# Retrieval of the last eight token tiles with a cyclic matrix folded twice

## The diff under test

The cyclic product of 512 features is folded once more, into sums and differences of quarters. The retrieval of a tile then has two cyclic-sum products of 256 columns (strip gq), two for the difference (strip gn), and the four negacyclic ones of 512 columns as before. VectorE folds the input once more (three operations more at most per tile, one of them in place), and after the retrieval it puts the two quarters together: a copy of one out of PSUM, then a sum and a difference into the bank ps, from which the residual is added. The bank ps therefore belongs to this work until the last tile is through. Two strips are made in place of one.

```diff
@@ retrieve_folded (TensorE)
             for a in range(ND):
-                g, off, lo = (GP, 384 - 128 * a, 0) if a < 4 else (GM, 896 - 128 * a, 512)
-                i = e.matmul(PC[:, lo:lo + 512], ZT[ch][:, 512 * a + 128 * j:512 * a + 128 * j + 128],
-                             g[:, off:off + 512], start=(a % 4 == 0), stop=(a % 4 == 3))
+                if a < 4:
+                    g, off, lo, n = GN if a > 1 else GQ, 128 - 128 * (a % 2), 256 * (a // 2), 256
+                else:
+                    g, off, lo, n = GM, 896 - 128 * a, 512, 512
+                i = e.matmul(PC[:, lo:lo + n], ZT[ch][:, 512 * a + 128 * j:512 * a + 128 * j + 128],
+                             g[:, off:off + n], start=(a in (0, 2, 4)), stop=(a in (1, 3, 7)))
@@ fold (VectorE)
-            e.tensor_tensor(dst[:, 0:512], src[:, 0:512], src[:, 512:1024], ALU.add)
-            e.tensor_tensor(dst[:, 512:1024], src[:, 0:512], src[:, 512:1024], ALU.subtract).then_inc(*folded.up(t))
+            e.tensor_tensor(dst[:, 512:1024], src[:, 0:512], src[:, 512:1024], ALU.subtract).then_inc(*fold_half.up(t, 0))
+            e.wait_ge(*fold_half[t, 0])
+            e.tensor_tensor(src[:, 0:512], src[:, 0:512], src[:, 512:1024], ALU.add).then_inc(*fold_half.up(t, 1))
+            e.wait_ge(*fold_half[t, 1])
+            e.tensor_tensor(dst[:, 0:256], src[:, 0:256], src[:, 256:512], ALU.add)
+            e.tensor_tensor(dst[:, 256:512], src[:, 0:256], src[:, 256:512], ALU.subtract).then_inc(*folded.up(t))
@@ strip_fold (VectorE)
-            e.wait_ge(*a_const["gp"])
-            e.tensor_copy(GP[:, 0:384], GP[:, 512:896]).then_inc(*fold_strip.up("gp"))
+            e.wait_ge(*fold_strip["diff"])
+            e.tensor_tensor(G32[:, 0:256], G2[:, 0:256], G2[:, 256:512], ALU.add).then_inc(*fold_strip.up("sum4"))
+            e.tensor_tensor(G32[:, 256:512], G2[:, 0:256], G2[:, 256:512], ALU.subtract).then_inc(*fold_strip.up("diff4"))
+            e.wait_ge(*a_const["gq"])
+            e.tensor_copy(GQ[:, 0:128], GQ[:, 256:384]).then_inc(*fold_strip.up("gq"))
+            e.wait_ge(*a_const["gn"])
+            e.tensor_scalar(GN[:, 0:128], GN[:, 256:384], -1.0, None, ALU.mult).then_inc(*fold_strip.up("gn"))
@@ v_folded (VectorE)
+            e.tensor_copy(QB[:], PC[:, 256:512]).then_inc(*quarter.up(t, 0))
+            e.wait_ge(*quarter[t, 0])
+            e.tensor_tensor(PS[:, 0:256], PC[:, 0:256], QB[:], ALU.add)
+            e.tensor_tensor(PS[:, 256:512], PC[:, 0:256], QB[:], ALU.subtract).then_inc(*quarter.up(t, 1))
+            e.wait_ge(*quarter[t, 1])
             for i, lo in enumerate((0, 512)):
-                e.scalar_tensor_tensor(v[:, lo:lo + 512], X[t][:, lo:lo + 512], r1, PC[:, 0:512],
+                e.scalar_tensor_tensor(v[:, lo:lo + 512], X[t][:, lo:lo + 512], r1, PS[:, 0:512],
                                        ALU.mult, ALU.add).then_inc(*v_half.up(t, i))
@@ first use of the bank ps in the pairs (TensorE; the same on ScalarE)
-        free.update(pc=v_done[15, 1], pc1=v_done[15, 1], ps=zt_v[3, 5],
+        free.update(pc=v_done[15, 1], pc1=v_done[15, 1], ps=v_done[15, 1],
@@ scalar_program
-        e.wait_ge(*fold_strip["sum"])
-        e.activation(GP[:, 384:896], G2[:, 0:512], AF.Identity, bias=0.0, scale=HG[:]).then_inc(*a_const.up("gp"))
+        e.wait_ge(*fold_strip["sum4"])
+        e.activation(GQ[:, 128:384], G32[:, 0:256], AF.Identity, bias=0.0, scale=QG[:]).then_inc(*a_const.up("gq"))
+        e.wait_ge(*fold_strip["diff4"])
+        e.activation(GN[:, 128:384], G32[:, 256:512], AF.Identity, bias=0.0, scale=QG[:]).then_inc(*a_const.up("gn"))
```

More of the change, by code:

```diff
@@ L136, in program @@
     S8B = col("s8b", 8)
-    Z, NHF, ONCE, HG = col("z", 1), col("nhf", 1), col("once", 1), col("hg", 1)
+    Z, NHF, ONCE, HG, QG = col("z", 1), col("nhf", 1), col("once", 1), col("hg", 1), col("qg", 1)
     R1, NB1 = col("r1"), col("nb1")
@@ L156, in program @@
     G32, _ = sbuf("g32", 1024, F32, 4096, WDOFF + 5 * 8192)
-    GP, _ = sbuf("gp", 896, BF16, 1792, WDOFF + 5 * 8192 + 4096)
+    QB, _ = sbuf("qb", 256, F32, 1024, GOFF)
+    GQ, _ = sbuf("gq", 384, BF16, 768, WDOFF + 5 * 8192 + 4096)
+    GN, _ = sbuf("gn", 384, BF16, 768, WDOFF + 5 * 8192 + 4096 + 896)
     GM, _ = sbuf("gm", 896, BF16, 1792, WDOFF + 5 * 8192 + 4096 + 1792)
@@ L221, in program @@
     v_const, bn_done, stat_done, zt_v, s8_done, v_half = (sig(n) for n in ("vconst", "bn", "stat", "ztv", "s8", "vhalf"))
-    v_done, x1_done, x2t_v, folded, fold_strip = (sig(n) for n in ("v", "x1", "x2tv", "fold", "gfold"))
+    v_done, x1_done, x2t_v, folded, fold_strip, fold_half, quarter = (
+        sig(n) for n in ("v", "x1", "x2tv", "fold", "gfold", "hfold", "quarter"))
     h_done, token_sum, part_done, fin_done = (sig(n) for n in ("h", "tsum", "part", "fin"))
@@ L244, in program @@
     ring = ["pc", "pc1", "ps", "pa0", "pa1", "pb0", "pb1"]
-    last = {"pc": v_done[15, 1], "pc1": v_done[15, 1], "ps": zt_v[3, 5], "pa0": silu_done[30], "pa1": h_done[30],
+    last = {"pc": v_done[15, 1], "pc1": v_done[15, 1], "ps": v_done[15, 1], "pa0": silu_done[30], "pa1": h_done[30],
             "pb0": silu_done[31], "pb1": h_done[31]}
@@ L369, in retrieve_folded @@
             if t == 8:
-                e.wait_ge(*fold_strip["gp"])
+                e.wait_ge(*fold_strip["gq"])
+                e.wait_ge(*fold_strip["gn"])
                 e.wait_ge(*fold_strip["gm"])
             for a in range(ND):
-                g, off, lo = (GP, 384 - 128 * a, 0) if a < 4 else (GM, 896 - 128 * a, 512)
-                i = e.matmul(PC[:, lo:lo + 512], ZT[ch][:, 512 * a + 128 * j:512 * a + 128 * j + 128],
-                             g[:, off:off + 512], start=(a % 4 == 0), stop=(a % 4 == 3))
+                if a < 4:
[4 more added lines that the diff above has]
+                             g[:, off:off + n], start=(a in (0, 2, 4)), stop=(a in (1, 3, 7)))
             i.then_inc(*retrieved.up(t, 1))
@@ L768, in vector_program @@
         e.wait_ge(*s8_done["diff"])
-        e.tensor_copy(S8[:], S8B[:]).then_inc(*s8_done.up("folded"))
+        e.tensor_tensor(S8[:, 0:2], S8B[:, 0:2], S8B[:, 2:4], ALU.add)
+        e.tensor_tensor(S8[:, 2:4], S8B[:, 0:2], S8B[:, 2:4], ALU.subtract)
+        e.tensor_copy(S8[:, 4:8], S8B[:, 4:8]).then_inc(*s8_done.up("folded"))
         x1_add(3)
@@ L1146, in scalar_program @@
         silu(3)
-        e.wait_ge(*p_const["hg"])
-        e.wait_ge(*fold_strip["sum"])
-        e.activation(GP[:, 384:896], G2[:, 0:512], AF.Identity, bias=0.0, scale=HG[:]).then_inc(*a_const.up("gp"))
+        e.wait_ge(*p_const["qg"])
+        e.wait_ge(*fold_strip["sum4"])
+        e.activation(GQ[:, 128:384], G32[:, 0:256], AF.Identity, bias=0.0, scale=QG[:]).then_inc(*a_const.up("gq"))
+        e.wait_ge(*fold_strip["diff4"])
+        e.activation(GN[:, 128:384], G32[:, 256:512], AF.Identity, bias=0.0, scale=QG[:]).then_inc(*a_const.up("gn"))
         e.wait_ge(*fold_strip["diff"])
@@ L1210, in pair @@
                 else:
-                    e.wait_ge(*(c_done[0, 3, "c", 0] if hf else zt_v[3, 5]))
+                    e.wait_ge(*(c_done[0, 3, "c", 0] if hf else v_done[15, 1]))
                 copy("u2", m, U2[m][:], b)
@@ L1423, in gpsimd_program @@
         e.tensor_scalar(HG[:], SCA[:, 1:2], 0.5, None, ALU.mult).then_inc(*p_const.up("hg"))
+        e.tensor_scalar(QG[:], SCA[:, 1:2], 0.25, None, ALU.mult).then_inc(*p_const.up("qg"))
         load_w(4)
```

## What the kernel has to compute

```python
def attn(x, bind_key, unbind_key, gate, decay):        # x: (8, 2048, 1024)
    bound = circ_conv(x, bind_key)                     # irfft(rfft(x) * rfft(key))
    d = sigmoid(decay)
    hologram = einsum('ts,bsd->btd', d ** (t - s) for t >= s, bound)
    return x + gate * circ_corr(hologram, unbind_key)  # irfft(rfft(h) * conj(rfft(key)))

x = x + layernorm(attn(layernorm(x)))
x = x + layernorm(ffn(layernorm(x)))   # ffn: (silu(x wg^T) * (x wu^T)) wd^T, hidden size 3072
```

## Baseline

| | |
|---|---|
| median of 3 runs | 554.98 us |
| the profiled execution | 555.21 us |
| its span on the slowest core | 553.7 us (all cores 550.2 to 553.7) |
| TensorE busy | 531.2 us, 96% of the span |
| VectorE, GpSimd, ScalarE busy | 61%, 56%, 43% |
| granted TensorE clock | 0.994 to 0.997 on the eight cores |

### Profiler output for the unedited kernel

The page is one execution under the profiler, slowest core; times in us unless marked ns, Lnnn a source line. Parts: engine busy times, 40 slices in busy tenths (PEclk is TensorE's granted clock), DMA queues, the critical chain, the costliest instruction groups (busy, mean ns, idle before and its releaser), DMA issues.

```text
span 553.7 us, 9125 instructions; the slowest of 8 cores (550.2 to 553.7 us)
## 1 busy us (share of the span) xinstructions
PE 531.2 (96%) x2592; PEld 244.9 (44%) x2592; DVE 340.0 (61%) x563; ACT 235.7 (43%) x365; POOL 308.7 (56%) x464
## 2 busy tenths in 40 slices
PE   8799999999999899999999998999999999999994
PEld 3344444444454444444444443444444444444442
DVE  3988746766787354689668656445544447345665
ACT  3667762136532556552123234554544455112321
POOL 3577774247545569920114599997788880011332
PEclk9999999999999999999999999999999999999998
DMA  7986518287996558444018758644445510621112
GB/s 216 333 203 177 153 43 144 41 132 161 184 185 139 88 128 166 76 78 153 0 78 173 186 114 153 120 94 77 77 77 94 101 36 1 187 117 77 76 56 97
DMA packets 26128, 66.33 MB, mean 120 GB/s; under 512 B 2272, under 2 KB 12128, under 8 KB 25312
## 3 DMA queue, kind: packets, MB, share of 16 engines
q0 software_dynamic: 8544, 31.46, 34.3%
q1 hardware_dynamic: 17104, 34.09, 18.1%
q10 hardware_dynamic: 432, 0.20, 0.1%
HBM read 80.42 MB, written 16.78 MB: 176 GB/s over the span
## 4 chain that ended last, share of the span: by engine, by line
PE 66%; POOL 11%; issue 7%; DVE 7%; DMA 4%; ACT 3%; DVEq 0%; POOLq 0%; ACTq 0%; SPq 0%
PE pa L496 10%; PE pb L496 9%; PE pc L496 9%; PE pa L554 7%; PE pb L554 6%; PE pa L402 4%; PE pb L402 4%; PE psc L496 4%; PE pc L554 4%; PE psc L554 3%; POOL r L1288 3%; DMA xsp<-x 2%; DMA out<-xr 2%; PE pb L408 2%; POOL r L1284 1%
## 5 line engine op out<-in xcount | busy, mean ns | idle before, releaser
L1284 POOL TENSOR_SCALAR r<-mv 128x1 f32<-128x1 f32 x32 | 11.3, 354 | 145.0 <-DVE mv L941 125.9
L402 PE MATMUL pa<-x2t,wgu 128*128 128x512 f16 x256 | 59.3, 379 | 0.0
L402 PE MATMUL pb<-x2t,wgu 128*128 128x512 f16 x256 | 58.8, 379 | 0.0
L1288 POOL TENSOR_TENSOR r<-r,nhf 128x1 f32<-128x1 f32 x64 | 41.1, 642 | 9.5
L402 PEld LDWEIGHTS pb<-x2t,wgu 128*128 128x128 f16 x256 | 24.5, 98 | 27.7
L402 PEld LDWEIGHTS pa<-x2t,wgu 128*128 128x128 f16 x256 | 24.5, 98 | 27.4
L832 DVE SCALAR_TENSOR_TENSOR hall<-sil,pa 128x512 f16<-128x512 f16 x9 | 6.2, 688 | 46.4 <-PE pa L496 46.4
L496 PE MATMUL pb<-x2n,wp 128*128 128x512 f16 x120 | 30.8, 379 | 0.0
L1063 ACT ACTIVATE x2s<-x,nb,r 128x1024 f16<-128x1024 f32 x16 | 19.9, 1241 | 21.9 <-POOL nb L1284 21.9
L1374 POOL TENSOR_TENSOR ws<-ws,wp 128x512 f16<-128x512 f16 x22 | 26.7, 1212 | 3.2
L1372 POOL TENSOR_TENSOR ws<-wp 128x512 f16<-128x512 f16 x22 | 25.7, 1166 | 1.4 <-PE pc L496 1.3
(11 more groups left out here) (314 smaller groups left out, 1241.0 us busy)
## 6 DMA issues: line engine op xcount, KB each, us to landing
wp<-wgu POOLq DMA_DIRECT2D x22, 512.0 KB, 8.3
x<-xin SPq DMA_DIRECT2D x16, 512.0 KB, 8.4
xsp<-x SPq DMA_DIRECT2D x16, 512.0 KB, 5.7
wgu<-wgu POOLq DMA_DIRECT2D x16, 512.0 KB, 7.9
wd<-wdt POOLq DMA_DIRECT2D x6, 1024.0 KB, 16.5
xr<-xsp SPq DMA_DIRECT2D x12, 512.0 KB, 7.3
out<-xr SPq DMA_DIRECT2D x11, 512.0 KB, 2.6
wa<-wgu POOLq DMA_DIRECT2D x8, 512.0 KB, 11.3
```

The source lines that it names most:

```text
L402: i = e.matmul(ten[:, 512 * half:512 * half + 512], WGU[wslot(f)][:, 1024 * half + 128 * d:1024 * half + 128 * d + 128], X2T[:, 1024 * d + ...
L1288: e.tensor_tensor(dst[:, t:t + 1], dst[:, t:t + 1], NHF[:], ALU.pow).then_inc(*rows.up(name, t))
```

## Measured

Slower: a run takes 1.3% more time than it did.

The changed kernel takes 563.85 us in the median (561.84 to 581.86, 5 runs). One run, 581.86 us, lies far off because two cores ran it at a lower granted clock (0.942, against about 0.99 on the others), and is left out of the ratio. The ratio to the kernel before is 1.0129, with a 95% interval of 1.0104 to 1.0153. It is slower by about 1.3%, or 7 us: 554.98 x 1.0129 = 562.1 us.

A forecast was written before the change was run, and what follows sets the result against it. TensorE was taken to set the pace: of 3.4 us saved, some 0.9, 1.7 and 0.8 us return as waits and the last tile's end takes most of the rest, giving 555.0 us, between 553.0 and 556.9 us.

The forecast's parts named there:

- the scan of tile 8: Scan of tile 8, just after the last fold before it, at about 92 us: a wait of about 0.9 us.
- the turn of tile 12: Turn already waiting 1.72 us for x2s: its wait grows by 1.2 us and 0.43 us; some 1.7 us return.
- the weight sums: GpSimd's row chain ends 1.2 us later; weight sums, ending at 217.6 and needed at 218.0 us, cost about 0.75 us.
- the end of the last tile: Last tile's additions end at 198.97 us, pairs need banks at 200.22 us: delay uses up that slack and the time won.
- TensorE sets the pace where the change acts: Where the change acts, TensorE is busy 96% of the span; between 110 and 200 us only one wait matters.
- The saving of 3.4 us: Cyclic products of a tile: 0.43 instead of 0.86 us; eight tiles give 3.4 us less TensorE work.
- The detour of 1.2 us per tile: VectorE after the retrieval: copy, sum and difference of 256 columns, about 0.35 us each, with handovers 1.2 us per tile.
- The fold, longer by 0.7 us: VectorE's fold of the input grows from two operations of 0.42 us by some 0.7 us.
- The pairs: Pairs need their banks at 200.22 us; the last tile's delay uses up the slack before that and the time won.

## Review

### Why the prediction was wrong

The prediction was 555.0 us (553.0 to 556.9), no change to speak of; the ratio of 1.0129 makes it 562.1 us. It credited TensorE with 3.4 us, gave 0.9, 1.7 and 0.8 us of it back as waits at the scan of tile 8, at the turn of tile 12 and for the weight sums, and let the end of the last tile take the rest.

The step that failed is its first one, that TensorE sets the pace where the change acts. The main cause of the 7 us is that in the second half of the stage (from the retrieval of tile 12) the in-order work of VectorE, GpSimd and ScalarE from a tile's retrieval to its turn sets it. Time taken from TensorE turns mostly into waits there, and the VectorE work that the change adds lengthens just that chain. On core 5 TensorE's new waits up to the first pair come to 5.8 us, and the granted clock, which falls after the longest of them, costs another 1.7 us, against 3.4 us of products saved. Four kernels, as ratios to the kernel before, show what the added work costs:

| narrow products with | ratio (95%) | in us |
|---|---|---|
| no added work per tile on VectorE | 0.9995 (0.9985 to 1.0004) | 554.7 |
| the longer fold only | 1.0026 (1.0010 to 1.0042) | 556.4 |
| the putting together of the quarters (the detour) only | 1.0059 (1.0037 to 1.0081) | 558.3 |
| both: the change | 1.0129 (1.0104 to 1.0153) | 562.1 |

Point by point:

- **The saving of 3.4 us, put on the path because TensorE is busy 96% of the span.** The size was right as work: a tile's four narrow products take 0.43 us where the wide ones took 0.86 us. The step that failed is that it would reach the end: with the narrow products alone the kernel took 554.7 us, no measurable gain. From the first scan product of tile 8 to the retrieval of tile 12 that kernel is faster by 1.6 us, as four tiles at 0.43 us say; from there to the first pair by only 33.85 - 33.50 = 0.35 us on core 5. TensorE comes 2.4 us sooner to the turn of tile 12, and x2s only 1.1 us: the wait grows from 1.72 to 3.08 us. On five of eight cores the clock fell after that wait, and there the second half is 1.0 to 2.5 us slower than before (200.95 - 164.61 = 36.3 us on core 7, the slowest). On the average of the eight cores of the profiled execution the 3.4 us go as follows: 1.4 us into the longer wait, 1.15 us into the clock, and 0.6 us are lost behind the first pair, which was not traced; next to nothing is left. So the chain took the saving in part directly and in part through the clock; the narrow products alone with that wait filled were not run, so what they would bring at full clock stays open. The share of busy time was an average; the wait of 1.72 us in the stage itself was the sign that TensorE was already ahead.
- **The detour of 1.2 us per tile.** It measured 1.39 us. I had taken half of 0.69 us for 256 columns, 0.35 us; the copy takes 0.42 us, so half the columns take more than half the time. The Trainium skill's page VectorE: DVE Perf Modes (the section on the TRN2 errata) has a part that does not shrink with the columns: 120 + columns cycles at 0.96 GHz from PSUM to SBUF, by which 256 columns would be an estimated 0.39 us; the trace's 0.42 us agrees roughly.
- **The fold, longer by 0.7 us.** It measured 1.54 against 0.76 us, so 0.78 us. The wait at the scan of tile 8 was forecast as 0.9 us and was 1.0 us. Overlooked were the same wait at the scan of tile 12 (1.2 us) and the turn of tile 9 (1.0 us). With one addition alone each of these two is at most 0.4 us. A likely reason, not tested by itself: before the change VectorE waited 1.1 us for the products of each of tiles 8 to 11, a slack into which either addition (0.78 and 1.39 us) all but fits, and the two together do not. Together they cost 1.34% over the narrow products alone, against 0.31% for the fold and 0.64% for the detour; of that difference of 2.2 us (the intervals leave 0 to 4 us) these two waits are 1.2 us, and the rest was not traced.
- **The wait at the turn of tile 12, forecast to grow by 1.2 + 0.43 us to 3.35 us.** It became 4.1 to 4.3 us. The step counted the detour too small and one retrieval too few: tile 12's own and tile 13's lie before the turn, and VectorE's start on tile 12 did not come earlier with the shorter retrieval (2.11 us after the retrieval's start, 2.07 us before the change). With 1.39 us and twice 0.43 us the sum is 3.97 us.
- **What came after that wait was not in the prediction at all: the clock.** On core 5 the way from the turn to the next retrieval took 3.85 instead of 2.17 us. With the wait filled with transposes it took 2.17 us at a granted clock of 1.00, and the kernel 559.9 instead of 562.1 us; the two intervals overlap, so by the times alone the 2.2 us are not certain, while the trace shows the 1.68 us directly, and that 0.8 us of them come back as a longer wait at the first pair. On the average of the eight cores the first pair began 1.1 us sooner (112.2 instead of 113.2 us after TensorE came to the scan of tile 8), so the clock's net price is about 1 us up to there.
- **The pairs.** The prediction let the last tile's later end use up its slack of 1.25 us and the time won; the wait for the banks is 0.2 us. That for the weight sums, forecast as 0.75 us, did not arise: the sums end at 222.86 us and are taken at 223.24 us, 0.4 us of slack as before, since GpSimd and TensorE both came 5.2 us later. A wait of 0.56 us for ScalarE's copy is new.

On core 5 the sum from the scan of tile 8 to the first pair is: new waits 1.01 + 0.95 + 1.22 + (4.09 - 1.72) + 0.22 = 5.77 us, clock 1.68 us, less 8 x 0.43 = 3.44 us, makes +4.0 us. Measured are +4.7 us (112.88 against 108.21 us from TensorE's arrival at that scan to the start of the first pair); some 0.15 us beside several of the waits are not counted as idle. On the average of the eight cores it is +5.0 us. Behind the first pair they lose another 1.3 us on average (0.4 us on core 5); the new wait of 0.56 us for ScalarE's copy may be part of it, the rest was not traced.

That the chain sets the pace, and not one wait in it, is shown by two kernels that keep the whole change and took the wait of 4.1 us at the turn of tile 12 away. With that turn two steps later the kernel took 559.9 us, with new waits of 2.7, 0.8 and 1.7 us. With four weight sums of GpSimd, which stood between the two row calculations of tile 12, moved into those of tile 13, the wait was gone and the kernel took 562.0 us, with 1.2, 2.5 and up to 1.9 us of wait at the next tiles. Which engine of the three would have to be relieved first was not tried.

### What to carry to other kernels

Before crediting a saving on an engine that is 96% busy, look in the very stage for a wait of that engine: where one stands, the saving can enlarge the wait, and work added to what it waits for adds to it (here 1.39 us added and 0.86 us saved made the wait 2.4 us longer). The number to compare is not the two engines' busy time but the chain from the shortened work to the next place where the first engine needs its outcome, in the program order of every engine on it. A wait that is taken away in one place shows nothing until the next ones have been read as well.

### What the runs showed of the hardware

An idle time of TensorE can cost more than itself, and not on every core alike. After 1.7 us without work the granted clock stayed at 1.00 on all eight cores (the kernel before). After 2.5 us it fell on three of eight (weight sums moved), after 2.7 to 2.9 us on four of eight (no detour) and on two of eight (later turn), after 3.1 us on five of eight (narrow products alone), and after 4.1 to 4.3 us on all sixteen cores of the two kernels that had such a wait. With the wait filled with transposes it stayed at 1.00 on all eight from 166 to 206 us.

At the lower level eight products of 512 columns took 186.77 - 183.35 = 3.42 us on core 7 of the kernel with the narrow products alone, at the upper one 185.96 - 184.23 = 1.73 us on core 5 of the kernel before. That is 1.2 and 2.4 columns per nanosecond, so these are the levels of 1.2 and 2.4 GHz. The Trainium skill's page TensorE: Matmul & The Clock Gate ("Wait — 56ns, not 53.3ns?") gives 426.7 and 215.7 ns from start to start for 512 columns at the two levels; the traces have 428 and 216 ns.

A product of half the columns does take half the time on TensorE: two of 256 columns took 176.57 - 176.35 = 0.22 us, as long as one of 512 columns (0.86 / 4 us), with the weights changed for each. On VectorE it did not: 0.42 us for a copy of 256 columns out of PSUM, 0.69 us for an operation on 512.
